# Mamba block with a mixture of experts on one core: output projection as two side projections, seed behind the gate, two dtx buffers, VectorE's side work between the two scans of a turn

## The chip, the cores and the metric

The kernel runs on one core of one Trainium2 chip. The metric is the device time of one launch in microseconds, less is better. Engines are named as in the profile: PE (TensorE), PEld (its weight loads), DVE (VectorE), ACT (ScalarE), POOL (GpSimd), SP (SyncE, which issues most DMAs).

## What is computed

For x of 8 x 1024 x 256 (float32), the output is x + mamba(xn) + moe(xn), where xn is the normalised x. Cut to what matters:

```python
# mamba, per batch row
x_ssm, x_gate = split(xn @ W_in + b_in)
x_conv = silu(causal_depthwise_conv(x_ssm, conv_w) + conv_b)       # 4 taps
Bm, Cm = split(x_conv @ W_bc + b_bc)                               # 16 states
dt = softplus(x_conv @ W_dt + b_dt);  A = -exp(A_log)
h = h * exp(dt * A) + (dt * x_conv) * B_t                          # per step, 256 x 16 states
y = sum_n(h * C_t) + x_conv * D
out = (y * silu(x_gate)) @ W_out + b_out
mamba = layernorm(out + xn) * ln_g + ln_b
# moe: top 2 of 8 experts, each  gelu(layernorm(xn @ w1 + b1) * g + b) @ w2 + b2,
# weighted, summed, + xn, layernorm
```

## The kernel before

Three stages follow one another. First (to about 299 us) x is normalised, projected and sorted by expert. Then 128 **turns** (to about 1749 us) each do two things at once: two of the 16 states of the scan over one chunk of 512 tokens, and one tile of 128 tokens of one expert's feed-forward net. 16 chunks of 8 turns (`pr` = 0 to 7) make the 128; a hardware loop runs 8 times over a pair of chunks, `half` 0 and then 1, so that every second chunk begins at the loop's back edge. At last the remaining expert tiles run, and a closing stage adds, normalises and stores.

Every engine works its own queue in the order in which the code is written, and semaphores tie the queues together. In a turn u (lines of the kernel before):

- DVE scans state 0 in two instructions (L1247, reads PSUM) and state 1 in one or two (L1256 or L1260), takes the statistics of the expert's hidden tile (L1282), multiplies state 1 by C (L1277), normalises the hidden tile (L1290), multiplies state 0 by C (L1277), and then does the side work of that turn, if there is any.
- ACT makes the decays of turn u+1: `decay0_of` half 0 (L650, behind scan 0), `decay1_of` (L656, behind scan 1), then `hidden_root` (L682, L684), then the side task's evacuation, `decay0_of` half 1 (L650), `copy_xT` (L666), `copy_y` (L672) and four GELUs (L690), with table loads between.
- PE transposes the hidden tile (L937), multiplies up for the next tile (L947, L949), spreads C (L966), does the side task (L1005), transposes the next x tile (L929), spreads C for the other state (L970), multiplies down (L957, L959) and adds up the states in psY (`add_up`, L978).
- POOL makes the two products of turn u+1 that the scans add (L536, `inflow_of`), behind both scans of turn u, and scatters an expert's output (L513).

psT is one PSUM bank that the hidden tile's transposes, the GELUs and the side tasks share in turns: a side task in turn u waits for turn u's GELUs, and the transposes of turn u+1 wait until ACT has taken the task's result.

Between two chunks psY changes hands several times. `add_up` has summed a chunk's 16 states in it. In turn 0 of the next chunk ACT copies the sum out (`copy_sum`, L734), which stands behind `hidden_root` in ACT's queue, PE transposes it back into psY (`transpose_sum`, L999), DVE multiplies by the gate into `gated` (`gate`, L1345), PE projects into psY (`project_out`, L1033), DVE adds the bias into mo_stage (`copy_mo`, L1303, in turn 1), and PE puts D times x_conv into psY (`seed`, L989), on which the next `add_up` builds.

## Time and profile before

| | us |
|---|---|
| median of 3 runs (1961.43 to 1969.56) | 1964.65 |
| profiled execution, its own time | 1966.13 |
| its span in the trace | 1964.4 |
| busy in it: PE, DVE, ACT, POOL | 1594.6, 1566.8, 1447.4, 976.1 |

The table sets the whole span's busy time beside the time; busy time says how full an engine is, not which one sets the end. The profiled execution's own time is 1.7 us over its span and 1.5 us over the median.

### The profile page before, as it was taken

The numbers are of one execution on the slowest core, as the hardware profiler recorded it, in microseconds if no ns is written. First come the engines' busy times: TensorE is split into PE (matmuls) and PEld (weight loads), VectorE is DVE, ScalarE is ACT, GpSimd is POOL, SyncE is SP. The second block draws the span as 40 slices with busy tenths as digits, with TensorE's granted clock in tenths as the row PEclk, the third lists the DMA queues.
The fourth block names the chain that finished last, engine by engine and source line by source line (L and its number), as shares of the span: only waits on it lengthen the run. The fifth ranks groups of instructions, "written<-read, shape, count | busy, mean of one in ns | idle before, by whom it ended". The sixth has DMA issues, their size and how long they took to land.

```text
span 1964.4 us, 30472 instructions
## 1 busy us (share of the span) xinstructions
PE 1594.6 (81%) x6910; PEld 1006.0 (51%) x6911; DVE 1566.8 (80%) x2546; ACT 1447.4 (74%) x2519; POOL 976.1 (50%) x563
## 2 busy tenths in 40 slices
PE   5665637897989788889888897988788888986699
PEld 4343414564556456555555564655556555553344
DVE  4544437998899799989988898899889888951797
ACT  3323336988788798969896887889698978876576
POOL 2545465655556555645654655556465546542000
PEclk9767668999989899989998998999899989999799
DMA  7965463333233333423333333334243333322894
GB/s 242 323 231 184 180 231 106 90 93 91 79 86 91 77 101 79 113 72 96 95 86 87 89 90 78 91 90 108 63 109 90 94 85 80 101 71 36 271 271 154
DMA packets 182634, 235.78 MB, mean 120 GB/s; under 512 B 45350, under 2 KB 148134, under 8 KB 182457
## 3 DMA queue, kind: packets, MB, share of 16 engines
q1 hardware_dynamic: 140828, 172.35, 28.6%
q0 software_dynamic: 26160, 36.06, 9.8%
q10 hardware_dynamic: 15472, 25.33, 3.5%
q8 instruction: 74, 1.21, 0.3%
q14 instruction: 100, 0.82, 0.1%
HBM read 149.98 MB, written 83.70 MB: 119 GB/s over the span
## 4 chain that ended last, share of the span: by engine, by line
PE 37%; DVE 26%; issue 14%; ACT 13%; another core or an unknown queue 2%; ACTq 2%; POOL 1%; DMA 1%; SPq 1%; DVEq 1%; POOLq 0%
DVE area L1247 8%; PE psX L957 6%; DVE area L1260 5%; DVE area L1256 4%; PE psH L947 4%; PE psY L978 3%; PE psT L1005 3%; DVE area L1277 3%; ACT area L656 3%; PE psY L1033 3%; PE psD L903 2%; PE psY L1111 2%; PE psY L1109 2%; PE psX L869 2%
## 5 line engine op out<-in xcount | busy, mean ns | idle before, releaser
L536 POOL TENSOR_TENSOR area<-area,more 128x1024 f32<-128x1024 f32 x258 | 604.2, 2360 | 622.1 <-DVE area L1256 334.4
L1277 DVE TENSOR_TENSOR area<-area,psD 128x1024 f32<-128x1024 f32 x256 | 311.2, 1216 | 46.0 <-PE psD L970 43.3
L947 PE MATMUL psH<-w_sb,ffn_xT 128*128 x544 | 275.5, 631 | 3.6 <-ACT ffn_xT L666 2.9
L957 PE MATMUL psX<-w_sb,h_T 128*128 x1088 | 276.5, 400 | 0.8 <-ACT y_out L672 0.8
L513 POOL DMA_INDIRECT expert_d<-y_out,meta x139 | 227.7, 1638 | 71.5 <-ACT y_out L672 45.3
L978 PE MATMUL psY<-ident,area 128*128 128x128 f32 x2048 | 250.8, 276 | 0.0
L650 ACT ACTIVATE psD<-area,A_sb 128x512 f32<-128x512 f32 x258 | 177.9, 690 | 89.5 <-DVE area L1277 63.6
L690 ACT ACTIVATE h_T<-psT,be_T,g_T 128x128 f32<-128x128 f32 x540 | 202.8, 460 | 44.9 <-PE psT L937 44.9
L957 PEld LDWEIGHTS psX<-w_sb,h_T 128*128 128x128 f32 x1088 | 218.3, 204 | 33.8 <-issue 1.1
L978 PEld LDWEIGHTS psY<-ident,area 128*128 128x128 f32 x2048 | 222.2, 141 | 15.1 <-issue 3.6
L656 ACT ACTIVATE area<-area,A_sb 128x512 f32<-128x512 f32 x258 | 171.6, 712 | 37.6 <-DVE area L1260 24.2
L505 POOL DMA_INDIRECT sorted_x<-area,place x128 | 128.0, 1000 | 142.3 <-DVE place L1225 105.4
L695 ACT ACT_TABLE_LOAD x136 | 174.5, 1283 | 2.5
L698 ACT ACT_TABLE_LOAD x135 | 173.2, 1283 | 2.5
L1247 DVE TENSOR_TENSOR_SCAN area<-psD,area 128x512 f32<-128x512 f32 x128 | 149.2, 1207 | 29.5 <-POOL area L536 26.7
L1247 DVE TENSOR_TENSOR_SCAN area<-psD,h_last,area 128x512 f32<-128x512 f32 x128 | 156.9, 1267 | 4.7 <-PE psY L978 4.5
L1260 DVE TENSOR_TENSOR_SCAN area<-area,h_last 128x512 f32<-128x512 f32 x128 | 155.8, 1258 | 0.0
L1256 DVE TENSOR_TENSOR_SCAN area<-area 128x1025 f32<-128x1025 f32 x64 | 145.1, 2267 | 0.0
L937 PE MATMUL psT<-ident,h_norm 128*128 128x128 f32 x540 | 87.3, 286 | 66.7 <-DVE h_norm L1290 37.6
L947 PEld LDWEIGHTS psH<-w_sb,ffn_xT 128*128 128x128 f32 x544 | 97.6, 200 | 82.3 <-issue 81.7
L1290 DVE TENSOR_SCALAR h_norm<-psH,hmv,hrs 128x512 f32<-128x512 f32 x135 | 108.8, 806 | 21.8 <-ACT hrs L684 21.8
L1282 DVE BATCH_NORM_STATS2 hstats<-psH 128x6 f32<-128x512 f32 x135 | 92.2, 683 | 40.2 <-PE psH L949 40.2
(181 smaller groups left out, 2537.0 us busy)
## 6 DMA issues: line engine op xcount, KB each, us to landing
more<-B_rows_d SPq DMA_DIRECT2D x130, 512.0 KB, 3.9
xin<-sorted_x SPq DMA_DIRECT2D x137, 128.0 KB
more<-ssm_d SPq DMA_DIRECT2D x18, 512.0 KB
area<-xnT_d SPq DMA_DIRECT2D x18, 512.0 KB
mamba_d<-mo_stage SPq DMA_DIRECT2D x17, 512.0 KB, 3.0
area<-L_attn_x SPq DMA_DIRECT2D x8, 1024.0 KB
xnT_d<-w_sb ACTq DMA_DIRECT2D x16, 512.0 KB, 3.6
expert_d<-area ACTq DMA_DIRECT2D x8, 1024.0 KB
```

Source lines behind the costliest of these rows:

```text
L513: pool.indirect_dma_start(out=expert_d, out_offset=bass.IndirectOffsetOnAxis(ap=meta_tok[:, slot, :], axis=0), in_=y_out[:, buf, :], in_of ...
L536: pool.tensor_tensor(inflow[:, k], dtx, B_rep[par][:, k].rearrange("p (a t) -> p a t", a=1).to_broadcast([P, KD, CHUNK]), ALU.mult).then_i ...
L650: nc.scalar.activation(decay0[hd], dt_sb[par][:, hd], ACT.Exp, scale=A_sb[:, hd, n:n + 1]).then_inc(S["exp0_done"], 1)
L656: e = nc.scalar.activation(decay[:, 0, hd], dt_sb[par][:, hd], ACT.Exp, scale=A_sb[:, hd, n:n + 1])
L690: a = nc.scalar.activation(h_T[:, buf, k, :], psT[:, k * P:(k + 1) * P], ACT.Gelu, scale=g1_T[:, bass.ds(e * KH + k, 1)], bias=be1_T[:, ba ...
L947: nc.tensor.matmul(psH[:, :], ffn_xT[:, k, :], w1_sb[:, bass.ds(e, 1), k, :].rearrange("p o h -> p (o h)"), start=(k == 0), stop=False)
L957: nc.tensor.matmul(psX[:, DIM:2 * DIM], h_T[:, buf, k, :], w2_sb[:, bass.ds(e, 1), k, :].rearrange("p o d -> p (o d)"), start=(k == 0), st ...
L978: m = nc.tensor.matmul(psY[:, q * DIM + hd * P:q * DIM + (hd + 1) * P], h_sb[:, 2 * buf + k, hd, q * P:(q + 1) * P], ident[:, :], is_trans ...
L1247: a = V.tensor_tensor_scan(h_sb[:, buf, hd], decay0[hd], inflow[:, 0, hd], 0.0 if half == 0 else h_last[:, hd, n:n + 1], ALU.mult, ALU.add)
L1256: a = V.tensor_tensor_scan(h_row[:, buf, 0:JOIN], decay_row[:, 0, 0:JOIN], inflow_row[:, 1, 0:JOIN], 0.0, ALU.mult, ALU.add)
L1260: a = V.tensor_tensor_scan(h_sb[:, buf, hd], decay[:, 0, hd], inflow[:, 1, hd], h_last[:, hd, n:n + 1], ALU.mult, ALU.add)
L1277: V.tensor_tensor(h, h, C_rep[k].rearrange("p (a t) -> p a t", a=1) .to_broadcast([P, KD, CHUNK]), ALU.mult).then_inc(S[f"hC{k}_done"], 1)
```

## The change

The table of side tasks becomes `TASKS = ["out0", "out1", "bc", "dt0", "dt1", "gate0", "gate1", None]`. The output projection goes to psT in two halves, in turns 0 and 1; its bias is added on PE by matmuls over three bfloat16 parts of b_out (`bo_rows`); ACT takes the halves to mo_stage (`take_out`) one turn later, and DVE's `copy_mo` is gone. The gate's two projections move to turns 5 and 6. `seed` waits for the gate (`y_gated`) and no longer for `copy_mo`. dtx, which `inflow_of` reads, gets a second buffer, so that `finish_dt` waits for an older product. DVE's side work stands between scan 0 and scan 1 of a turn; the two taps and the gate that were interleaved in turn 0 are one convolution between the scans, and the gate behind everything else. The residue (`bc_residue`, L1325) goes from the end of turn 3 to turn 4, and `bc_lowest` (L1331) from the end of turn 4 to turn 5.

```diff
-TASKS = [None, "gate0", "bc", "dt0", "dt1", "gate1", None, None]
+TASKS = ["out0", "out1", "bc", "dt0", "dt1", "gate0", "gate1", None]
...
-                        if pr == 2:
+                        if pr == TASKS.index("out1") + 2:
                             store_mamba(c)
...
+            def take_out(c, j, src):
+
+                act.wait_ge(S["out_ready"], 2 * c + j + 1)
+                nc.scalar.activation(mo_stage[:, j * CHUNK:(j + 1) * CHUNK], src, ACT.Copy).then_inc(S["mo_copied"], 1)
...
                         if pr == 0:
                             copy_sum(c)
+                        elif pr <= 2:
+                            take_out(c, pr - 1, psT[:, :])
                         elif TASKS[pr - 1] is not None:
                             take(TASKS[pr - 1], g, ahead)
...
+                if u == MAMBA_TURNS:
+                    for j in range(2):
+                        take_out(CHUNKS, j, psY[:, j * CHUNK:(j + 1) * CHUNK])
...
                 if c is not None:
-                    pe.wait_ge(S["mo_copied"], c + 1)
+                    pe.wait_ge(S["y_gated"], c + 1)
...
-            def project_out(c):
+            def project_out(c, j, dst):
 
                 pe.wait_ge(S["y_gated"], c + 1)
-                for q in range(TPC):
+                for i in range(2):
+                    q, v = 2 * j + i, dst[:, i * DIM:(i + 1) * DIM]
                     for k in range(KD):
-                        m = nc.tensor.matmul(psY[:, q * DIM:(q + 1) * DIM], gated[:, k, q * P:(q + 1) * P], W_out_sb[:, k, :],
-                                             start=(k == 0), stop=(k == KD - 1))
+                        nc.tensor.matmul(v, gated[:, k, q * P:(q + 1) * P], W_out_sb[:, k, :], start=(k == 0), stop=False)
+                    m = nc.tensor.matmul(v, ones_bf[:, :], bo_rows[:, :], start=False, stop=True)
                 m.then_inc(S["out_ready"], 1)
...
                         spread_C0(u + 1, state[0], par, g)
-                        if pr == 0:
-                            project_out(c)
                         if TASKS[pr] is not None:
                             pe.wait_ge(S["gelu_done"], u + 1 + 1)
+                        if pr < 2:
+                            project_out(c, pr, psT[:, :])
+                        elif TASKS[pr] is not None:
                             task(TASKS[pr], g)
...
-                dve.wait_ge(S["dbx_done"], g * STATE + 2)
-                V.tensor_tensor(dtx, dt_sb[par], x_conv, ALU.mult).then_inc(S["dtx_ready"], 1)
+                if not isinstance(g, int):
+                    dve.wait_ge(S["dbx_done"], (g - 1) * STATE + 2)
+                V.tensor_tensor(dtx[par], dt_sb[par], x_conv, ALU.mult).then_inc(S["dtx_ready"], 1)
...
                             scan0_of(u, pr * 2, half)
+                            if pr <= CONV_TURN:
+                                convolve(g, pr)
+                            if pr == CONV_TURN:
+                                pad_left(half == 0)
+                            if pr == BC_TAKEN + 1:
+                                bc_residue(g, ahead)
+                            if pr == BC_TAKEN + 2:
+                                bc_lowest(g, ahead)
+                            if pr == DT_TAKEN + 1:
+                                finish_dt(g, ahead)
                             scan1_of(u, pr * 2 + 1, half)
                             if half == 0:
                                 keep_last(u, pr * 2)
                             hidden_stats(u)
-                            if pr == 1:
-                                copy_mo(c)
                             times_C(u, pr * 2 + 1, 1, half)
                             hidden_norm(u)
                             times_C(u, pr * 2, 0, half)
-                            if pr == CONV_TURN - 1:
-                                convolve(g, 0, range(0, 2))
+                            if pr == 0:
                                 gate(c, ahead)
-                                convolve(g, 0, range(2, TAPS))
...
```

Outside the turns, b_out is loaded, split into three bfloat16 parts and stored and read back beside the other biases (one more small DMA each way on SP's queue), and its broadcast load on ACT's queue is gone.

Three places show how the queues change. On DVE, turn 0 of a chunk with `half` 0, from scan 0 on (the scans print as SCALAR_TENSOR_TENSOR of 128x512 and 128x1025). Before:

```order
L1247 SCALAR_TENSOR_TENSOR area<-psD,area 128x512
L1254 REGISTER_ALU
L1256 SCALAR_TENSOR_TENSOR area<-area 128x1025
L1267 REGISTER_ALU
L1269 COPY h_last<-area 128x2x2
L1282 BN_STATS hstats<-psH 128x6
```

After:

```order
L1266 SCALAR_TENSOR_TENSOR area<-psD,area 128x512
L1321 ISA
L1325 TENSOR_SCALAR more<-more,conv_w_sb,conv_b_sb 128x512
L74 ISA
L1328 SCALAR_TENSOR_TENSOR more<-more,conv_w_sb 128x512
L74 REGISTER_ALU
L1328 SCALAR_TENSOR_TENSOR more<-more,conv_w_sb 128x512
L74 REGISTER_ALU
L1328 SCALAR_TENSOR_TENSOR more<-more,conv_w_sb 128x512
L1273 REGISTER_ALU
L1275 SCALAR_TENSOR_TENSOR area<-area 128x1025
L1286 REGISTER_ALU
```

The four instructions of the convolution now stand ahead of scan 1, so ahead of the statistics and of all that waits for either.

On PE, turn 0, from the bias of the up product on. Before:

```order
L949 MATMUL psH<-b_rows,ones_bf 128x512
L966 MATMUL psD<-more,pick 128x512
L1030 REGISTER_ALU
L1033 MATMUL psY<-W_out_sb,more 128x256 x8
L923 REGISTER_ALU
L929 MATMUL psX<-ident,xin 128x128 x2
L970 MATMUL psD<-more,pick 128x512
```

After:

```order
L964 MATMUL psH<-b_rows,ones_bf 128x512
L981 MATMUL psD<-more,pick 128x512
L1046 REGISTER_ALU
L1050 MATMUL psT<-W_out_sb,more 128x256 x2
L1051 MATMUL psT<-bo_rows,ones_bf 128x256
L1050 MATMUL psT<-W_out_sb,more 128x256 x2
L1051 MATMUL psT<-bo_rows,ones_bf 128x256
L938 REGISTER_ALU
L944 MATMUL psX<-ident,xin 128x128 x2
L985 MATMUL psD<-more,pick 128x512
```

Half of the projection has left turn 0, two bias products have come, and the target is psT, not psY; turn 1 has the same four rows where one of the gate's projections stood.

On DVE, turn 6 of the same chunk, from the last product with C of turn 5 on, after the change:

```order
L1296 TENSOR_TENSOR area<-area,psD 128x2x512
L1263 ISA
L1265 REGISTER_ALU
L1266 SCALAR_TENSOR_TENSOR area<-psD,area 128x512
L1265 REGISTER_ALU
L1266 SCALAR_TENSOR_TENSOR area<-psD,area 128x512
L1348 TENSOR_TENSOR area<-area,more 128x1024
L74 REGISTER_ALU
L1351 ISA
L1352 TENSOR_TENSOR area<-area 128x1024
L1273 REGISTER_ALU
L1275 SCALAR_TENSOR_TENSOR area<-area 128x1025
```

The two products of `finish_dt` (L1336 and L1339 before, L1348 and L1352 now) stood behind the last product with C of turn 6 and now stand ahead of its second scan.

## Rows read from the trace of the kernel before

**Rows 1.** The 128 turns as one stretch: busy us, granted clock, DMA share, GB/s

```profile
299.00:1749.00 1450.00, 1250.61 (x5820) 810.16 (x5821) 1295.50 (x1520) 1212.14 (x2065) 813.22 (x386) 0.95 0.34 89
```

**Rows 2.** Chain that ended last, 1116 to 1153 us (start, us, what)

```profile
1116.72 2.45 DVE area L1247 x2
1119.17 2.37 DVE area L1260 x2
...
1123.22 1.01 ACT mo_stage L734
...
1124.28 1.97 PE psY L999 x8
...
1133.21 3.46 PE psY L1033 x16
...
1138.83 0.21 PE psX L959
...
1145.56 1.72 PE psT L1005 x4
...
1149.66 1.91 PE psY L978 x16
```

**Rows 3.** Same chain, 1030 to 1046 us: a chunk at the back edge

```profile
1035.52 3.94 issue
```

**Rows 4.** Timeline of DVE: a convolution with nothing in its way

```profile
1052.75 0.54 DVE L1313 TENSOR_SCALAR more<-more,conv_w_sb,conv_b_sb 128x512 f32<-128x512 f32 x1
1053.33 2.33 DVE L1316 SCALAR_TENSOR_TENSOR more<-more,conv_w_sb 128x512 f32<-128x512 f32 x3
```

**Rows 5.** Timeline of ACT: the GELUs of turn 0, `half` 1

```profile
1132.14 1.50 ACT L690 ACTIVATE h_T<-psT,be_T,g_T 128x128 f32<-128x128 f32 x4
```

**Rows 6.** Timeline of ACT, turns 4 and 5 of both halves (idle before, releaser)

```profile
1079.32 1.34 ACT L656 ACTIVATE area<-area,A_sb 128x512 f32<-128x512 f32 x2 [0.65 <-DVE area L1256]
...
1089.64 1.34 ACT L656 ACTIVATE area<-area,A_sb 128x512 f32<-128x512 f32 x2 [0.18 <-DVE area L1256]
...
1167.79 1.33 ACT L656 ACTIVATE area<-area,A_sb 128x512 f32<-128x512 f32 x2 [1.09 <-DVE area L1260]
...
1178.39 1.33 ACT L656 ACTIVATE area<-area,A_sb 128x512 f32<-128x512 f32 x2 [0.47 <-DVE area L1260]
```

**Rows 7.** Timelines of DVE and POOL, turns 3 and 4, `half` 1

```profile
1157.79 4.69 POOL L536 TENSOR_TENSOR area<-area,more 128x1024 f32<-128x1024 f32 x2 [2.55 <-DVE area L1260]
...
1161.41 1.62 DVE L1325 TENSOR_TENSOR more<-more 96x512 f32<-96x512 f32 x1
...
1172.83 0.68 DVE L1331 TENSOR_TENSOR more<-more 32x512 bf16<-32x512 f32 x1 [1.22 <-ACT more L724]
```

**Rows 8.** Timelines of DVE and ACT, turns 6 and 7, `half` 0

```profile
1102.66 1.22 DVE L1277 TENSOR_TENSOR area<-area,psD 128x1024 f32<-128x1024 f32 x1 [3.06 <-PE psD L970]
...
1105.65 1.22 DVE L1336 TENSOR_TENSOR area<-area,more 128x1024 f32<-128x1024 f32 x1
...
1103.92 0.69 ACT L650 ACTIVATE psD<-area,A_sb 128x512 f32<-128x512 f32 x1 [1.01 <-DVE area L1277]
...
1114.61 0.20 ACT L684 ACTIVATE hrs<-hln 128x1 f32<-128x1 f32 x1
...
1114.87 0.81 DVE L1290 TENSOR_SCALAR h_norm<-psH,hmv,hrs 128x512 f32<-128x512 f32 x1
```

**Rows 9.** Timeline of PE: turn 0 of two chunks, both `half` 1

```profile
1133.05 3.62 PE L1033 MATMUL psY<-W_out_sb,more 128*128 128x256 f32 x16
...
1305.90 1.09 PE L999 MATMUL psY<-ident,mo_stage 128*128 128x128 f32 x8 [3.30 <-ACT mo_stage L734]
...
1312.00 3.62 PE L1033 MATMUL psY<-W_out_sb,more 128*128 128x256 f32 x16
```

**Rows 10.** Timelines of DVE and PE behind the last of the 128 turns

```profile
1757.47 1.22 DVE L1303 TENSOR_TENSOR mo_stage<-psY,b_out_rep 128x1024 f32<-128x1024 f32 x1 [4.37 <-PE psY L1033]
...
1760.98 0.66 PE L937 MATMUL psT<-ident,h_norm 128*128 128x128 f32 x4 [3.55 <-DVE h_norm L1290]
```

More of the change, by code:

```diff
@@ L171, in build_program @@
         x_conv = scan_area.take(KD, CHUNK)
-        dtx = scan_area.take(KD, CHUNK)
+        dtx = [scan_area.take(KD, CHUNK)]
         gate_silu = [scan_area.take(KD, CHUNK)]
@@ L177, in build_program @@
         gate_silu.append(scan_area.take(KD, CHUNK))
+        dtx.append(scan_area.take(KD, CHUNK))
         dt_sb.append(scan_area.take(KD, CHUNK))
@@ L527, in _, with inflow_of @@
                 pool.memset(v[:, :, CHUNK:CHUNK + 1], 0.0).then_inc(S["join_zero"], 1)
-            def inflow_of(v, n, k, g, chunk):
+            def inflow_of(v, n, k, g, chunk, dtx):
                 par = n // 2 % 2
@@ L539, in _ @@
             for k in range(2):
-                inflow_of(0, k, k, 0, 0)
+                inflow_of(0, k, k, 0, 0, dtx[0])
             with pool.Fori(0, BATCH) as b:
@@ L546, in _ @@
                         chunk = c + (pr + 1) // PAIRS
-                        inflow_of(u + 1, (pr * 2 + 2) % STATE, 0, c + 1, chunk)
+                        given = dtx[half if pr < PAIRS - 1 else 1 - half]
+                        inflow_of(u + 1, (pr * 2 + 2) % STATE, 0, c + 1, chunk, given)
                         y_at_hand(u - 1)
-                        inflow_of(u + 1, (pr * 2 + 3) % STATE, 1, c + 1, chunk)
+                        inflow_of(u + 1, (pr * 2 + 3) % STATE, 1, c + 1, chunk, given)
                         scatter_y((pr - 1 - LAG) % RING, (pr - 1) % 2)
@@ L1090, in _ @@
                             add_up(u, pr % 2)
-            project_out(CHUNKS)
+            for j in range(2):
+                project_out(CHUNKS, j, psY[:, j * CHUNK:(j + 1) * CHUNK])
             for u in range(MAMBA_TURNS, FFN_TURNS):
@@ L1422, in _ @@
             gate(CHUNKS, 1)
-            copy_mo(CHUNKS)
             with dve.Fori(MAMBA_TURNS, FFN_TURNS) as u:
```

43 lines of the change are left out of this document (16 added, 27 removed).

## The prediction

> **What bounds the kernel now.** I read the stretches first. In the 128 turns DVE is busy 1295.5 of 1450 us and ACT 1212.1 [rows 1], so no engine is full. The table cannot say which wait ends last; that needs the chain of waits. A chunk of `half` 1 starts with its first scan at 1116.72. The chain runs DVE scan 0, DVE scan 1, ACT's `decay1_of` and `hidden_root`, ACT's `copy_sum` at 1123.22, and `transpose_sum` at 1124.28; from there it stays on PE without a gap, through `project_out`, `seed`, `add_up`, the whole of turn 1 and the end of its `add_up` at 1151.57 [rows 2]. So the first third of a chunk is set by one thing: when DVE finishes scan 1 of turn 0, and how much PE does after it. In a chunk of `half` 0 the chain is the same, with a 3.94 us gap on PE at the loop's back edge [rows 3].
>
> From turn 2 on, ACT is nearly full. Its waits there are small: for scan 1 in turns 4 and 5, 0.65 and 0.18 us in `half` 0, 1.09 and 0.47 us in `half` 1 [rows 6], and about 1 us in turn 6 for the product with C [rows 8]. Everything that DVE waits for in turns 4 to 6 comes behind ACT: 1.22 us for ACT's L724 before `bc_lowest` [rows 7] and 3.06 us for PE's L970 in turn 6 [rows 8], which stands behind a side task that waits for GELUs. In turn 7 ACT writes hrs at 1114.61 to 1114.81 and DVE's normalisation, L1290, starts at 1114.87 [rows 8]: it had no slack to ACT.
>
> **The change part by part**, for one chunk, as a shift of the chain against before.
>
> 1. *Convolution ahead of scan 1 in turn 0.* It costs 0.54 + 2.33 = 2.87 us [rows 4]. Before, it stood behind the last product with C and delayed only the next scan 0. Now `scan1_done` of turn 0 comes 2.87 us later. Queued behind it: on ACT `decay1_of`, `hidden_root` (which also waits for the statistics) and `copy_sum`; on PE `transpose_sum`, which is next in PE's queue and already waits 3.30 us [rows 9]. PE has nothing else to do there. So **+2.87**, all on the chain.
> 2. *Half of the projection leaves turn 0, the bias comes.* 3.46 us of `project_out` [rows 2] become 1.73 plus two bias products of 0.21 us each; a product of three partitions by 256 columns takes 0.21 us on the chain (L959) [rows 2]. 2.15 against 3.46: **-1.31**.
> 3. *The new wait for the GELUs.* psT is shared, so out0 in turn 0 waits for turn 0's GELUs. In `half` 1 those end at 1132.14 + 1.50 = 1133.64 [rows 5], where `project_out` started at 1133.05 [rows 9]; both move with PE's multiply down before them, so the gap stays: **+0.5** with the semaphore (L1033's predecessor ends at 1133.2 on the chain [rows 2]). In `half` 0 the back edge puts PE later than ACT: 0.
> 4. *out1 in the place of gate0 in turn 1.* 2.15 for 1.72 us [rows 2]: **+0.43** in `half` 1, where `add_up` of turn 1 ends the chain. In `half` 0 `add_up` of turn 1 is not on that path, since ACT is the later one there: 0, with +0.43 as the other end.
> 5. *The seed without `copy_mo`, and `copy_mo` gone.* `seed` followed the multiply down without a gap, so PE gains 0. DVE loses 17 instructions of 1.22 us [rows 10] and the waits before them, but in turn 1 it waits for PE all the same: the next product with C needs PE's L970, which is behind out0.
> 6. *Residue and `bc_lowest`.* In turn 3 the residue took 1.62 us, to 1163.03, because POOL's product ran until 1162.48 [rows 7]. The like instruction of 512 columns, `bc_lowest`, took 0.68 [rows 7], and I take that for the residue behind scan 0 of turn 4, where POOL has finished. So scan 1 of turn 4 comes up to 0.94 us sooner, and ACT's wait for it shrinks by 0.94 (`half` 1) or 0.65 (`half` 0, all of it). `bc_lowest` a turn later no longer waits 1.22 us, which frees ACT's wait in turn 5, 0.47 or 0.18 [rows 6]. Together **-1.41** and **-0.83**. If POOL were still in the way, 0 of the 0.94.
> 7. *`finish_dt` ahead of scan 1 in turn 6.* Its 1.22 + 1.22 us [rows 8] fit into the 3.06 us that DVE waits there. DVE reaches turn 7 some 2.4 us sooner, and gets nothing for it: ACT's GELUs, the gate's SiLU and two table loads run through to hrs at 1114.81 [rows 8]. **0**; up to -2.44 if ACT gave way. The second dtx buffer removes a wait that the trace does not show: 0.
> 8. *gate1 in turn 6, its evacuation in turn 7.* PE's 1.72 us lie where PE waited for scan 0 of turn 7. ACT's evacuation, as long as others of 128x512 (0.69, L650 [rows 8]), comes behind `hidden_root` of turn 7, and ACT then waits for scan 1 of the next chunk anyway, longer than before: 0. The evacuation of out0 falls in ACT's wait of turn 1, and that of out1 takes gate0's place: 0.
>
> The sum is 2.87 - 1.31 - 0.83 = +0.73 for `half` 0 and 2.87 - 1.31 + 0.5 + 0.43 - 1.41 = +1.08 for `half` 1, 14.5 us for 8 of each.
>
> 9. *PE's clock.* With 3.30 us of idleness the transposes took 1.97 us in one chunk and 1.09 in another, and from the transposes to `project_out` it was 8.77 us (1124.28 to 1133.05) or 6.10 (1305.90 to 1312.00) [rows 2, 9]: the first ran at the lower level, 1.2 GHz, the second at 2.4. Two of the eight chunks of `half` 1 were fast. The idleness grows to about 6.2 us (3.30 + 2.87), so I take these two as slow, at 2.67 each if all of it passes through and 1 if part is absorbed: **+3.7** for both. For the other chunks, 0 as the value taken, 2.67 each as the upper end.
> 10. *The end.* Behind the last turn DVE's statistics waited for `copy_mo` (1757.47), and PE's next transposes started at 1760.98 [rows 10]. Now they need only PE's own projection, which ended just before 1757.47, with four biases of 0.21 us, until about 1758.3: -2.7. ACT's two evacuations of 0.69 come back in: +1.4. **-1.3**.
>
> The loads of b_out run ahead of or beside other loads; 0. All in all 14.5 + 3.7 - 1.3 = **+16.9 us**. The trace is of an execution of 1966.13 us (a span of 1964.4 and 1.7 around it), so the sum gives 1983.0 for it; the median of the runs shown is 1.5 us lower, 1964.65, and gives 1981.6. I say 1982, which is 0.9% slower.
>
> **Two rules of the Trainium skill against rows.** First POOL and DVE. The row: the residue ended 0.55 us after POOL's product, and took 1.62 us where its like took 0.68 [rows 7]. The Trainium skill (SBUF — State Buffer, "Who interferes with whom") says that DVE and GpSimd lock a shared port pair for a whole instruction and the loser blocks. The trace agrees. By that rule the other side instructions gain too, most of all the first convolution tap, but they are not on the path where they stood.
>
> Second PE's clock. The row: the same transposes at 1.97 or 1.09 us after the same 3.30 us wait [rows 2, 9]. The Trainium skill (TensorE: Matmul & The Clock Gate, "HAM oscillation — how this bites in real kernels") warns that an idle spell between bursts of matmuls makes each burst start at the lower clock. It speaks against this change, which makes that spell longer in every chunk; by it the time would be the 2000 to 2019 us of the second rival below, by the rows the 1982 of the sum.
>
> **The rivals.**
>
> *Faster: DVE, not ACT, sets turns 6 and 7.* Then `finish_dt` inside the wait brings the next chunk forward by its 2.44 us, 39 us over 16 chunks: 1982 - 39 = 1943. For it: DVE is the busiest engine of the turns [rows 1], and `copy_mo` with its waits (4.37 us in one place [rows 10]) is gone from it. Against it: L1290 follows ACT's hrs by 0.06 us [rows 8]. It decides once ACT can be 1.1 us earlier in each chunk; ACT's own waits in turn 6 of about 1.0 us could just give that. 0.23.
>
> *Slower still: the clock.* If the longer spell keeps PE at 1.2 GHz beyond the two products that were slow already, each of the other 14 chunks pays up to 2.67 us more, 37 us: 2019; half of it, 2000. 0.14.
>
> *No change: the shift is absorbed.* The two fast chunks show that PE's chain can be 2.67 us shorter while the chunk gains less than that, so part of a delay may vanish as well. If 1 us of the 2.87 vanishes in each chunk, the sum is +1: 1966. 0.17.
>
> *The forecast*, 8 to 27 us over: 0.46.
>
> **How the numbers follow.** About 0.5% (9.8 us) is what a measurement of this kernel can tell from no change. Faster is the first rival, 0.23; within it the third, 0.17; slower the forecast and the clock, 0.60. The likeliest case alone reaches from 1972 to 1992. The range leaves out the deep end of the faster rival and the far end of the clock: 1946 to 2002.
>
> **What would show it.** In the changed kernel PE's wait before `transpose_sum` is about 6 us instead of 3.3 in `half` 1, and ACT's `decay1_of` in turn 0 waits some 2.5 us for DVE's scan 1. The convolution in turn 0 takes 2.9 us. PE's out0 waits about 0.5 us for the GELUs in `half` 1. In turns 1 and 2 DVE waits for L970's successor, about 2.5 us a time. The residue takes 0.7 us. In turn 6 DVE's wait for C is under 1 us, and in turn 7 it waits 1.5 to 2 us for hrs: if it does not, step 7 is wrong and the first rival holds. The first scans of two chunks stand about 1 us further apart than before. I am wrong at step 1 if `copy_sum` starts less than 9 us after the chunk's first scan.

## The result and the profile after

The changed kernel takes 2005.47 us, the median of 4 runs (2003.07 to 2012.63), beside 1966.37 us (1961.43 to 1969.56) for the kernel before in the same session. The ratio is 1.0203 with a 95% interval of 1.0179 to 1.0227: 39 us slower. The prediction said slower, 1982 us, +17. The direction was right and the size was less than half of what came; 2005 also lies above the range, 1946 to 2002. The profiled execution has a span of 2004.0 us.

The 128 turns as one stretch, the row that answers to [rows 1] (columns as there: PE, PEld, DVE, ACT, POOL busy, granted clock, DMA share, GB/s):

```profile
295.00:1784.00 1489.00, 1280.32 (x5891) 818.49 (x5891) 1263.54 (x1504) 1226.35 (x2098) 804.49 (x387) 0.93 0.34 87
```

DVE is busy 32 us less in the turns and the turns last 39 us longer. So DVE's work is not what sets them: something waits more. What DVE waits for, from the view of waits over the whole program (us in total, times, longest):

```profile
DVE area L1266 <- PE psY L993: 74.7, 55, 2.7
DVE h_norm L1309 <- ACT hrs L689: 67.0, 39, 9.9
```

Scan 0 (L1266) waits 74.7 us for PE's `add_up` (L993), where the kernel before waited 6.9, and the normalisation 67.0 us for ACT's hrs, where it was 21.8. So the delay comes to DVE from PE and ACT. Where it comes from shows in one chunk of `half` 1. The timeline of ACT in turn 0 (compare [rows 2]; lines have moved: `decay1_of` L661, `copy_sum` L744):

```profile
1134.91 0.69 ACT L655 ACTIVATE psD<-area,A_sb 128x512 f32<-128x512 f32 x1
1138.50 1.34 ACT L661 ACTIVATE area<-area,A_sb 128x512 f32<-128x512 f32 x2 [2.90 <-DVE area L1279]
...
1140.16 1.01 ACT L744 ACTIVATE mo_stage<-psY 128x1024 f32<-128x1024 f32 x1
```

The timeline of PE in turns 0 and 1 of that chunk (compare [rows 9]):

```profile
1132.78 1.97 PE L993 MATMUL psY<-ident,area 128*128 128x128 f32 x16
...
1141.22 1.97 PE L1014 MATMUL psY<-ident,mo_stage 128*128 128x128 f32 x8 [5.83 <-ACT mo_stage L744]
1142.98 3.49 PE L972 MATMUL psX<-w_sb,h_T 128*128 x8
...
1150.39 1.13 PE L1050 MATMUL psT<-W_out_sb,more 128*128 128x256 f32 x4 [0.48 <-ACT h_T L695]
...
1155.46 2.05 PE L1004 MATMUL psY<-diagD,area 128*128 128x128 f32 x16
1157.35 1.91 PE L993 MATMUL psY<-ident,area 128*128 128x128 f32 x16
```

And the timeline of DVE from the start of the chunk to the start of the next:

```profile
1130.84 2.45 DVE L1266 TENSOR_TENSOR_SCAN area<-psD,h_last,area 128x512 f32<-128x512 f32 x2
1133.21 0.52 DVE L1325 TENSOR_SCALAR more<-more,conv_w_sb,conv_b_sb 128x512 f32<-128x512 f32 x1
1133.76 2.33 DVE L1328 SCALAR_TENSOR_TENSOR more<-more,conv_w_sb 128x512 f32<-128x512 f32 x3
1136.01 2.45 DVE L1279 TENSOR_TENSOR_SCAN area<-area,h_last 128x512 f32<-128x512 f32 x2
...
1159.48 2.46 DVE L1266 TENSOR_TENSOR_SCAN area<-psD,h_last,area 128x512 f32<-128x512 f32 x2 [2.71 <-PE psY L993]
...
1167.74 0.81 DVE L1309 TENSOR_SCALAR h_norm<-psH,hmv,hrs 128x512 f32<-128x512 f32 x1 [1.42 <-ACT hrs L689]
...
1181.21 0.67 DVE L1337 TENSOR_TENSOR more<-more 96x512 f32<-96x512 f32 x1
...
1211.65 2.46 DVE L1266 TENSOR_TENSOR_SCAN area<-psD,h_last,area 128x512 f32<-128x512 f32 x2 [1.06 <-PE psY L993]
...
1219.62 0.81 DVE L1309 TENSOR_SCALAR h_norm<-psH,hmv,hrs 128x512 f32<-128x512 f32 x1 [1.15 <-ACT hrs L689]
```

Read them in this order. DVE puts the convolution between its scans, so scan 1 ends 2.9 us later; ACT sits idle for 2.90 us before `decay1_of`; `copy_sum`, whose input PE's `add_up` has left at 1134.75 (1132.78 + 1.97), starts at 1140.16, 9.32 us after the chunk's first scan (6.50 before, [rows 2]); PE waits 5.83 us for it, not 3.30 [rows 9], and runs the transposes at the lower of its two clock levels (1.97 us); `add_up` of turn 0 ends at 1159.26 (1157.35 + 1.91), and scan 0 of turn 2 waits 2.71 us for exactly that. The rest of the chunk follows with waits of 0.6 to 1.4 us for `add_up` and hrs.

A second, separate loss is behind the turns. The timeline of PE in the second tile there, and what SyncE's queue waited for in 1780 to 1806 us:

```profile
1801.18 0.69 PE L944 MATMUL psX<-ident,xin 128*128 128x128 f32 x2 [5.72 <-DMA meta<-sorted_x]
```

```profile
SPq L391 <- ACT mo_stage L728: 21.9, 1, 21.9
```

L391 is `store_mamba(CHUNKS)`. It stands ahead of the remaining `load_tile` issues in SyncE's queue, and now waits for ACT's `take_out`, which stands behind a GELU; a tile load queued behind it comes late, and PE waits 5.72 us for it. The store stood in the same place before, and waited for DVE's `copy_mo` (what SyncE's queue waited for in 1740 to 1770 us of the kernel before):

```profile
SPq L387 <- DVE mo_stage L1303: 19.3, 1, 19.3
```

But the load behind it was issued 9.1 us after PE's last group of `transpose_sum` began (1759.89 and 1750.75), and is now issued 14.0 us after it (1798.70 and 1784.72). Before, PE did not wait for the tile.

The time of a turn in each kernel, worked out from the timeline of DVE as the distance between the first scans of successive turns, median over the chunks of one `half` (of `half` 1 the first seven, since the last has no turn behind it); "turns" is from the first scan of turn 0 to that of turn 127:

| kernel | half | t0 | t1 | t2 | t3 | t4 | t5 | t6 | t7 | turns |
|---|---|---|---|---|---|---|---|---|---|---|
| before | 0 | 13.0 | 19.0 | 9.4 | 9.8 | 10.3 | 8.9 | 14.0 | 8.6 | 1437.5 |
| | 1 | 13.2 | 12.6 | 9.0 | 10.1 | 10.6 | 8.9 | 13.0 | 9.9 | |
| after | 0 | 13.2 | 19.2 | 9.8 | 9.2 | 9.2 | 10.6 | 11.9 | 10.1 | 1473.3 |
| | 1 | 13.5 | 15.1 | 10.1 | 9.2 | 9.2 | 10.9 | 12.7 | 11.5 | |
| e1 (side work behind) | 0 | 13.0 | 17.4 | 9.8 | 9.8 | 10.3 | 8.9 | 12.8 | 8.6 | 1415.4 |
| | 1 | 13.2 | 12.3 | 8.6 | 10.1 | 10.6 | 8.9 | 13.1 | 9.9 | |
| e9 (copy_sum early) | 0 | 12.5 | 15.3 | 9.8 | 9.2 | 9.2 | 10.6 | 11.9 | 10.1 | 1402.4 |
| | 1 | 12.5 | 11.5 | 10.5 | 9.2 | 9.2 | 10.9 | 11.1 | 12.0 | |

The median length of a whole chunk rises by 0.7 us in `half` 0, from 93.2 to 93.8, and by 4.1 in `half` 1, from 88.1 to 92.3. So most of the 35.8 us of the turns is of `half` 1's chunks. Ahead of the first scan the changed kernel is 4.2 us quicker (295.6 for 299.8). That is not shown to be a gain of the change: e1 and e3 have the same code there and take 302.2 and 301.6. From the first scan of turn 127 on, the changed kernel is 8 us slower, about the late tile; 35.8 - 4.2 + 8 = 39.6, the difference of the two spans.

### The profile page after: what moved, and what is told of

The parts are those of the page before. It is cut to its first block and busy times, and to the rows that moved or that the text cites. A ratio compares the mean times of both kernels' runs of the same rounds, so it can differ in the third digit from the quotient of the medians.

```text
span 2004.0 us, 30665 instructions
## 1 busy us (share of the span) xinstructions
PE 1622.9 (81%) x6978; PEld 1011.7 (50%) x6979; DVE 1533.8 (77%) x2529; ACT 1461.6 (73%) x2553; POOL 966.9 (48%) x563
## 5 line engine op out<-in xcount | busy, mean ns | idle before, releaser
L972 PE MATMUL psX<-w_sb,h_T 128*128 x1088 | 282.9, 406 | 0.8 <-ACT y_out L677 0.8
L517 POOL DMA_INDIRECT expert_d<-y_out,meta x139 | 218.5, 1572 | 78.9 <-ACT y_out L677 52.9
L993 PE MATMUL psY<-ident,area 128*128 128x128 f32 x2048 | 250.8, 276 | 0.0
L972 PEld LDWEIGHTS psX<-w_sb,h_T 128*128 128x128 f32 x1088 | 225.2, 209 | 34.6 <-issue 0.9
L661 ACT ACTIVATE area<-area,A_sb 128x512 f32<-128x512 f32 x258 | 171.4, 711 | 81.8 <-DVE area L1279 44.1
L993 PEld LDWEIGHTS psY<-ident,area 128*128 128x128 f32 x2048 | 222.2, 141 | 15.1 <-issue 3.6
L1266 DVE TENSOR_TENSOR_SCAN area<-psD,area 128x512 f32<-128x512 f32 x128 | 149.3, 1208 | 63.5 <-PE psY L993 36.2
L1266 DVE TENSOR_TENSOR_SCAN area<-psD,h_last,area 128x512 f32<-128x512 f32 x128 | 157.0, 1268 | 38.5 <-PE psY L993 38.5
L1279 DVE TENSOR_TENSOR_SCAN area<-area,h_last 128x512 f32<-128x512 f32 x128 | 156.7, 1265 | 0.3
L952 PE MATMUL psT<-ident,h_norm 128*128 128x128 f32 x540 | 86.8, 285 | 48.7 <-issue 27.7
L671 ACT ACTIVATE ffn_xT<-psX 128x256 f32<-128x256 f32 x136 | 51.4, 378 | 99.8 <-issue 79.0
```

The lines of the kernel that those rows point to most:

```text
L517: pool.indirect_dma_start(out=expert_d, out_offset=bass.IndirectOffsetOnAxis(ap=meta_tok[:, slot, :], axis=0), in_=y_out[:, buf, :], in_of ...
L661: e = nc.scalar.activation(decay[:, 0, hd], dt_sb[par][:, hd], ACT.Exp, scale=A_sb[:, hd, n:n + 1])
L972: nc.tensor.matmul(psX[:, DIM:2 * DIM], h_T[:, buf, k, :], w2_sb[:, bass.ds(e, 1), k, :].rearrange("p o d -> p (o d)"), start=(k == 0), st ...
L993: m = nc.tensor.matmul(psY[:, q * DIM + hd * P:q * DIM + (hd + 1) * P], h_sb[:, 2 * buf + k, hd, q * P:(q + 1) * P], ident[:, :], is_trans ...
L1266: a = V.tensor_tensor_scan(h_sb[:, buf, hd], decay0[hd], inflow[:, 0, hd], 0.0 if half == 0 else h_last[:, hd, n:n + 1], ALU.mult, ALU.add)
```

## The experiments

All ratios below are against the kernel before, each run beside it on the same chip; 0.1% is 2 us. Twelve kernels ran.

### First four: is it the place of VectorE's work, or the new table?

**e1.** The changed kernel with VectorE's side work behind the C multiplications, as before; table, projection in halves, seed and dtx buffers stay.

```
 scan0_of(u, pr * 2, half)
-if pr <= CONV_TURN:
-    convolve(g, pr)
...
 times_C(u, pr * 2, 0, half)
-if pr == 0:
+if pr == CONV_TURN - 1:
+    convolve(g, 0, range(0, 2))
     gate(c, ahead)
+    convolve(g, 0, range(2, TAPS))
+if pr == CONV_TURN:
+    convolve(g, 1)
+    pad_left(half == 0)
+if pr == BC_TAKEN:
+    bc_residue(g, ahead)
...
```

> The kernel after with VectorE's side work (both convolutions, residue, bc_lowest, finish_dt) put back behind the C multiplications, where the kernel before has it; the table of side projections, the output projection in two halves, the seed behind the gate and the two dtx buffers stay. Theory P (the place of the side work costs: in turn 0 the 2.87 us convolution delays decay1_of, copy_sum, the projection and add_up, which in half 1 holds the scans of turns 2 and 3): about 30 of the 39 us come back, 1972 to 1980; the 8 us of the late tile load behind the turns stay. Rival T (the new table costs: GELU waits, another side projection in turns 1, 5 and 6): the time stays at 1995 or above.

Measured: 1954.17 us, ratio 0.9914 [0.9897, 0.9931]. More than the whole loss comes back: 57 us by the ratios (1.0203 - 0.9914, on 1970). The new table is not a cost at all; with the old places it makes the kernel 0.9% faster, tail and all. The rival T is out; theory P named the right place, and its 30 us were too few.

**e2.** Only turn 0's convolution is put back, round the gate; the other side work stays between the scans.

> The kernel after with only the convolution of turn 0 put back behind the C multiplications, round the gate; all other side work stays between the scans. Theory P in its narrow form (this one place carries the loss, about 1.5 to 2.5 us in each of 8 to 16 chunks): 1975 to 1985. Theory P in its wide form (finish_dt, residue and bc_lowest between the scans cost as well in turns 3 to 6): 1985 to 1995. Rival T: 2000 or above.

Measured: 1963.3 us, 0.9969 [0.9954, 0.9985]. This one place carries 2.34%, 46 us, of the 57. It gave more than even the narrow form expected (1975 to 1985).

**e3.** The store of the last chunk's output behind three tile loads.

```
-            store_mamba(CHUNKS)
             for u in range(MAMBA_TURNS, FFN_TURNS):
                 load_tile(u + 2, (u + 2) % RING)
+                if u == MAMBA_TURNS + 2:
+                    store_mamba(CHUNKS)
```

> The kernel after with SyncE's store of the last chunk's output put behind three tile loads of the part behind the turns, not ahead of them. Theory Q (the store waits for ScalarE's two copies, which stand behind a GELU, and the tile loads are queued behind it on SyncE: TensorE waits 5.7 us for a tile once): 1995 to 2000. Rival: the closing part would be held by something else anyway, 2003 to 2007.

Measured: 2002.13 us, 1.016 [1.0147, 1.0173]: 0.43% or 8 us less than the changed kernel. That is 2 us over the range expected and 1 under the rival's. The mechanism shows in its timeline of PE: the transposes of the same tile follow their predecessor with no wait.

```profile
1799.70 0.39 PE L965 MATMUL psH<-b_rows,ones_bf 3*128 x1
1800.02 0.44 PE L945 MATMUL psX<-ident,xin 128*128 128x128 f32 x2
```

The intervals of the two ratios just fail to overlap, so the size is known only roughly; e5 measures it again. In the traces the stretch from the first scan of turn 127 on is 6.6 us shorter (228.4 for 235.0).

**e4.** The other corner: the kernel before, with its own table, and only the places changed (`finish_dt` stays behind).

```
 scan0_of(u, pr * 2, half)
+if pr <= CONV_TURN:
+    convolve(g, pr)
...
+if pr == BC_TAKEN + 1:
+    bc_residue(g, ahead)
+if pr == BC_TAKEN + 2:
+    bc_lowest(g, ahead)
 scan1_of(u, pr * 2 + 1, half)
```

> The kernel before with VectorE's convolutions, residue and bc_lowest put between the two scans of a turn, and nothing else of the change (finish_dt stays behind the C multiplications, since with one dtx buffer it can't stand ahead of scan 1; table, output projection in one piece, seed and copy_mo as before). Theory P: the loss comes with the place, 1985 to 1998. Rival T: 1962 to 1970.

Measured: 2003.17 us, 1.0168 [1.0155, 1.0181]. The places alone, without anything else of the change, cost 33 us: a little over the upper end that was expected. PE's waits for `copy_sum` are as long as in the changed kernel, 6.1 us in `half` 1, although the table is the old one.

### Second four: what each of the other places costs

All start from e1. **e5** adds the mended tail of e3. **e6** moves only `bc_residue` and `bc_lowest` between the scans, **e7** only `finish_dt`, **e8** only the second convolution with `pad_left`. Each of the three has its own of these lines alone:

```
 scan0_of(u, pr * 2, half)
+if pr == BC_TAKEN + 1:
+    bc_residue(g, ahead)
+if pr == BC_TAKEN + 2:
+    bc_lowest(g, ahead)
+if pr == DT_TAKEN + 1:
+    finish_dt(g, ahead)
+if pr == CONV_TURN:
+    convolve(g, 1)
+    pad_left(half == 0)
 scan1_of(u, pr * 2 + 1, half)
```

> The first experiment's kernel (new table, side work back behind the C multiplications) with the third one's change as well (SyncE's last store behind three tile loads). The two losses stand in different parts of the program, so they should add: 1954 less 8, 1944 to 1949. If the wait for the tile only hid something else once the turns are faster: 1952 to 1956.

Measured: 1937.18 us, 0.9855 [0.9832, 0.9878]; 0.59% or 12 us below e1, and 7 us below the range expected. The traces put 8.7 of them behind the turns (225.8 us from the first scan of turn 127 on, for 234.5), and 8.2 into the turns, where the two kernels do not differ: there `transpose_sum` ran at the lower clock level in one chunk of `half` 1 in e1 and in none in e5. The tail's loss adds to the other, as far as these intervals tell. Against the kernel before, the rest of the change (table, halves, seed behind the gate, no `copy_mo`) with its tail mended is a gain of 1.45%, 29 us.

> The fifth kernel's relative without the mended tail: the first experiment's kernel with only bc_residue and bc_lowest put between the scans, each one turn on, where they no longer meet GpSimd and ScalarE's copy. The recorded step 6 (the moved waits are gained, 1.41 and 0.83 us per chunk): 1954 less 18, 1934 to 1940. Rival G (the gain of turns 3 and 4, about 0.9 us each, is given back in turn 5, where TensorE then holds the scan and residue has slid onto the path): 1950 to 1960.

Measured: 1948.32 us, 0.9902 [0.9883, 0.992]. Against e1's 0.9914 that is 2 us, inside the intervals: rival G, 2 us under its range. The waits are gained and lost again. The timeline of DVE in turns 4 to 6 of a chunk of `half` 1 in e6:

```profile
1144.15 0.66 DVE L1337 TENSOR_TENSOR more<-more 96x512 f32<-96x512 f32 x1
...
1153.52 0.68 DVE L1343 TENSOR_TENSOR more<-more 32x512 bf16<-32x512 f32 x1
...
1159.63 1.22 DVE L1296 TENSOR_TENSOR area<-area,psD 128x1024 f32<-128x1024 f32 x1 [2.13 <-PE psD L985]
...
1163.58 2.46 DVE L1266 TENSOR_TENSOR_SCAN area<-psD,h_last,area 128x512 f32<-128x512 f32 x2 [0.88 <-PE psY L993]
```

The residue takes 0.66 us and `bc_lowest` no longer waits, as predicted; turns 3 and 4 are 1.0 and 1.4 us shorter than in e1. Then DVE waits 2.13 us for PE's `spread_C1` and 0.88 for `add_up`, and turn 5 is 12.5 us long where e1's is 8.9. In PE's timeline of the same turn stands why:

```profile
1155.41 3.68 PE L1020 MATMUL psT<-area,W_dt_sb 128*128 128x512 f32 x4 [1.63 <-ACT h_T L695]
```

DVE has run ahead, but PE's side task waits for ACT's GELUs, and runs at the lower clock level. In e1 the same task of the same turn waited as long and ran at the higher:

```profile
1162.54 1.98 PE L1020 MATMUL psT<-area,W_dt_sb 128*128 128x512 f32 x4 [1.62 <-ACT h_T L695]
```

So of the 3.6 us by which turn 5 is longer, 1.7 are the clock of this one task. Turn 6 then gives 1.1 back. In `half` 0 it is the same: over the eight chunks turns 3 and 4 are 14.0 us shorter than in e1 and turn 5 is 12.3 longer.

> The first experiment's kernel with only finish_dt put between the scans of turn 6. The recorded step 7 (nothing, or up to 2.44 us per chunk gained, as VectorE waited there for the scan's other inputs): 1930 to 1955. Rival P (2.4 us of work ahead of scan 1 delay decay1_of and the next turn's sum as the convolution does; part of it shows in turn 7): 1957 to 1975.

Measured: 1960.71 us, 0.9959 [0.9936, 0.9981]: 0.45%, 9 us over e1, in the range of rival P and not in that of step 7. In `half` 1 turn 6 gets shorter and turn 7 as much longer (11.1 and 12.0, where e1 has 13.1 and 9.9), since DVE now waits for hrs in turn 7. The timeline of DVE in e7:

```profile
1195.27 0.81 DVE L1309 TENSOR_SCALAR h_norm<-psH,hmv,hrs 128x512 f32<-128x512 f32 x1 [1.92 <-ACT hrs L689]
```

In `half` 0 the two turns together grow from 21.4 to 22.8 us, but turn 1 shrinks, and a whole chunk grows by only 0.3. In `half` 1 turns 2 and 5 grow, by 0.9 and 1.7 us, though nothing was moved in them: in turn 5 the task of W_dt again takes 3.50 us at the lower level, behind a wait of 1.63. The profiled execution took 1965.9 us, 5 more than the median; its turns are 14.1 us longer than e1's, 11.9 of them in `half` 1.

> The first experiment's kernel with only the second convolution and pad_left put between the scans of turn 1. Rival P (scan 1 and ScalarE's decay1_of come 2.9 us later in turn 1 too, and the sum of turn 1 then holds a scan of turn 2 in half 1): 1960 to 1975. Rival S (turn 1 has slack, since its GELU and norm come late anyway; what is added is absorbed): 1948 to 1958.

Measured: 1970.07 us, 1.0006 [0.9991, 1.002]: 0.92%, 18 us over e1. This place was in no step of the prediction. The path begins as in turn 0: ACT's work behind `decay1_of` comes late. The timeline of ACT in turn 1 of a chunk of `half` 1 in e8 (in e1 the same wait is 1.66 us):

```profile
1132.18 1.34 ACT L661 ACTIVATE area<-area,A_sb 128x512 f32<-128x512 f32 x2 [4.56 <-DVE area L1279]
```

And the timeline of PE in turns 1 and 2 of that chunk:

```profile
1134.98 0.63 PE L952 MATMUL psT<-ident,h_norm 128*128 128x128 f32 x4 [0.59 <-ACT mo_stage L728]
...
1138.54 1.13 PE L1050 MATMUL psT<-W_out_sb,more 128*128 128x256 f32 x4 [0.48 <-ACT h_T L695]
```

PE's transposes wait for `take_out`, the take of out0 that ACT does behind `decay1_of` and `hidden_root` of turn 1. Then GELU and hrs of turn 2 are late, and turn 2 lasts 10.5 us instead of 8.6. Turn 1 itself is 0.8 us shorter (11.5 for 12.3), since the first instruction of the convolution takes 0.52 us between the scans and took 1.34 behind the product in e1, where it was on DVE's path to the next scan. The rest is elsewhere: turn 6 of `half` 1 lasts 14.5 us instead of 13.1, though nothing was moved in it. The timeline of PE there, first in e8, then in e1, shows the same wait and another clock level:

```profile
1181.17 2.94 PE L1020 MATMUL psT<-area,W_in_sb 128*128 128x512 f32 x4 [2.53 <-ACT h_T L695]
```

```profile
1174.11 1.98 PE L1020 MATMUL psT<-area,W_in_sb 128*128 128x512 f32 x4 [2.53 <-ACT h_T L695]
```

Summed over the chunks, turns 1 and 2 have 10.6 of the 19.4 us by which the turns of e8's profiled execution are longer than e1's, and turns 5 to 7 have 8.8.

e6, e7 and e8 sum to -2 + 9 + 18 = 25 us, and e2, which has all three, is only 0.55% or 11 us above e1: they do not add. Which of them overlap was not taken apart.

### Last four: the path itself

**e9.** The changed kernel, VectorE's order untouched. ACT's `copy_sum` needs nothing from `decay1_of`; it only stood behind it in the queue.

```
 decay0_of(u + 1, 0, state[0], g, par)
+if pr == 0:
+    copy_sum(c)
 decay1_of(u + 1, state[1], par)
 hidden_root(u)
-if pr == 0:
-    copy_sum(c)
...
```

> The kernel after with ScalarE's copy_sum in turn 0 moved ahead of decay1_of, which waits for scan 1 (and so for the convolution); VectorE's order is not touched. The path that my step 1 names (convolution, scan 1, decay1_of, hidden_root, copy_sum, transpose_sum): with copy_sum taken off it, most of the convolution's 48 us come back, 1955 to 1975, and TensorE's wait before transpose_sum falls from 5.8 to about 1 us. Rival H (the delay reaches the turn by the hidden norm, GELU and scan 1 themselves, not by the sum): 1995 or above.

Measured: 1936.53 us, 0.9824 [0.9785, 0.9863]. Moving one ScalarE copy gains 3.8% against the changed kernel, 75 us, more than was expected (1955 to 1975) and more than undoing all the places. The view of one line, the transposes that wait for the copy, before and after the move (total us, times), first in the changed kernel, then in e9:

```profile
  ACT mo_stage L744: 204.7, 33
```

```profile
  ACT mo_stage L744: 67.3, 32
```

and in the kernel before:

```profile
  ACT mo_stage L734: 123.8, 33
```

In e9's timeline of PE the transposes run at the higher clock level behind a short wait, although the convolution still stands between the scans:

```profile
1095.22 1.09 PE L1014 MATMUL psY<-ident,mo_stage 128*128 128x128 f32 x8 [1.20 <-ACT mo_stage L744]
```

So the delay reached the turn through `copy_sum`. The theory that the norm and GELU pass it on (H) expected 1995 or above. DVE's waits say the same: those of scan 0 for `add_up` fall from 74.7 to 48.5 us, while those for hrs stay, 70.4 for 67.0, and so do not account for it.

How much of the gain is the clock has an upper bound in PE's busy time between the first scans of turns 0 and 127. The matmuls are the same in the changed kernel, e1 and e9, and take 1265.9, 1238.6 and 1238.1 us. So the clock can have at most some 28 of the 75 us (an estimate: it takes all of PE's longer work as lying on the path); the rest is waiting.

**e10.** e5 with `copy_sum` early too.

> The fifth kernel (new table, side work behind, mended tail, 1937) with copy_sum ahead of decay1_of as well. TensorE waits 3.3 us for the copy there once per chunk; if the path by copy_sum sets the turn also in this order, 0.7 to 2 us per chunk are gained: 1905 to 1926. Rival (in this order VectorE sets turn 0, and the copy only delays decay1_of by its 1 us): 1935 to 1950.

Measured: 1923.92 us, 0.9773 [0.974, 0.9806]. 0.8%, 16 us below e5. The two traces show only 2 us of that: the profiled execution of e5 took 4 us less than its median and that of e10 7 us more. Between the first scans of turns 0 and 127 e10 takes 1403.9 us and e9 takes 1402.4: with the copy off the path, these traces show no difference between side work between the scans and behind. What is left between e9 and e10 is the tail, 237.0 and 225.5 us.

**e11.** Two of the four steps of turn 0's convolution between the scans, two behind the gate.

> The kernel after with two of the four steps of turn 0's convolution between the scans (1.3 us) and two behind the gate. If the loss is proportional to the work ahead of scan 1, it lies between the kernel after and the second experiment: about 1980 to 1990. If there is slack that the first part of it uses up: 1963 to 1972. If any work there costs the same (a missed slot): 2000 or above.

Measured: 1981.8 us, 1.0067 [1.0043, 1.009]. With none ahead the ratio is 0.9969 (e2), with all four 1.0203: the first half costs 1.0% and the second 1.4%. There is no slack that the first part would use up. PE's waits for the copy sum to 154.7 us, between 121.8 (e2) and 204.7.

**e12.** e10 with `bc_residue` and `bc_lowest` between the scans.

> The tenth kernel with bc_residue and bc_lowest between the scans. Rival G of the sixth experiment (gain of turns 3 and 4 given back in turn 5): within 5 us of the tenth kernel. The recorded step 6: 15 to 18 below it.

Measured: 1926.16 us, 0.9786 [0.975, 0.9822]; no difference from e10. Again nothing of the 15 to 18 us of step 6. e10 and e12 are the fastest of the series, 2.3 and 2.1% below the kernel before.

## Why the prediction was right in sign and wrong in size

By its own steps, in us for the whole program (16 chunks), worked out from differences of the ratios on 1970 us:

| step | said | measured | from |
|---|---|---|---|
| 1, convolution of turn 0 | +46 | +46 | after - e2 |
| 2 to 5, halves, waits, seed, `copy_mo`; 9, clock, for these | -14 | -29 | e5 - before |
| 6, residue and `bc_lowest` | -18 | -2 | e6 - e1 |
| (none), convolution of turn 1 | 0 | +18 alone | e8 - e1 |
| 7, `finish_dt` | 0 | +9 alone | e7 - e1 |
| those three together | -18 | +11 | e2 - e1 |
| 9, clock | +4 | in the others | |
| 10, the end | -1 | +12 (e1 - e5), +8 (after - e3) | |
| sum | +17 | +40 | |

The four differences 46 + 11 + 12 - 29 lead from the kernel before to the changed one by way of e5, e1 and e2, so that they sum to the whole by themselves; what they tell is how it divides. The -29 holds the end of the program as step 10 saw it: with the store out of the way it takes 1.3 us less in e5's trace than in that of the kernel before, what step 10 said.

The 23 us between 17 and 40 are, by the rows of the table: 29 of the three places that step 6, step 7 and no step stood for (11 in place of -18), 13 of step 10 (12 in place of -1), less 15 that steps 2 to 5 gave beyond the 14 said and the 4 of the clock.

**Step 1 was right**, in its chain and in its size. Every link that it names stands in the rows: [2.90 <-DVE area L1279] before `decay1_of`, `copy_sum` at 9.32 us, 5.83 us before `transpose_sum`. e9 shows the chain by cutting it, e11 that the loss grows with the work. Summed over the chunks, turns 0 and 1 are 20.7 us longer than in e2 in `half` 0 and 24.9 in `half` 1, 2.6 and 3.1 us per chunk where 2.87 was said. The clock is in it too, so that the close agreement of 46 with 16 times 2.87 is in part luck: in `half` 1 4 of the 8 groups of these transposes took 1.97 us in e2, and all 8 in the changed kernel. But PE is busy only 7.2 us more in the turns (1265.9 for 1258.7) for the same matmuls, so at most about 7 of the 46 us are the clock (an estimate, as above).

**Step 6 failed, and it is the largest miss of a written step.** Both its observations came true: the residue fell from 1.62 to 0.67 us, and `bc_lowest` waits no more. The error is to count an instruction's shorter time as a shorter chunk. Turns 3 and 4 became 2 to 2.4 us shorter in `half` 1 and turn 5 two or more longer, in the changed kernel and in e6: the next thing that ends last there is PE's side task behind ACT's GELUs, at the lower clock level besides. The prediction did not ask what ends last once these waits are gone.

**A step is missing.** The prediction costed the convolution in turn 0 and did not cost the same move in turn 1. It costs 18 us by itself, and by the trace about half of that is the same mechanism: ACT's `decay1_of` is queued ahead of `take_out` and the GELUs, so the convolution between the scans delays them. The other half is in turns 5 to 7, most of it in turn 6 of `half` 1, where PE's clock level differs; why it does stays open. The prediction also held that a faster first convolution tap would gain nothing, as it was not on the path; in turn 1 of `half` 1 it was, and gained 0.8 us.

**Step 7 held in `half` 1 only, and is not where most of e7's loss lies.** In `half` 1 of e7 turns 6 and 7 together last 23.1 us and in e1 23.0, the 0 that it said, with DVE waiting for hrs in turn 7 as it said. In `half` 0 they last 1.4 us more in the median, 8.4 us summed over the chunks: turn 7 starts behind a wait of 1.67 us for `add_up`, in a turn in which PE's W_in task took 2.46 us for 1.98 in e5. But turn 1 of `half` 0 is 5.6 us shorter in sum, and most of the loss, 10.9 of 14.1 us, is in turns 2 and 5 of `half` 1, which have no part of step 7 in them; PE's clock level is what differs in the row of turn 5, and turn 2 was not followed up. The faster rival is out as a forecast: e7 was slower, not faster. Its premise was half right, since in `half` 0 DVE's `finish_dt` did run up to the first scan of turn 7 in the kernel before; once it was moved, PE's `add_up` came last.

**Step 10 failed on a queue.** It counted ACT's two copies and PE's four biases, but not SyncE, where the store that waits for the second copy stands ahead of a tile load. It cost 8 to 12 us by the ratios, 6.6 to 8.7 by the stretches behind the turns.

**Steps 2 to 5 were too cautious: step 5 in one half, and the clock was on the wrong side.** Step 3's wait is there, 0.48 us; the half projection takes 2.55 us (1150.39 to 1152.94) where 2.15 was said. By these two alone the gain would have been smaller than said. Summed over the chunks, though, the turns of e5 are 18.8 us shorter than before in `half` 0, where 10.5 were said, and 11.5 in `half` 1, where 3.0 were.

In `half` 0, 11.8 of the 18.8 are in turn 1, where step 5 put `copy_mo` at nothing. The timeline of DVE in turn 1 of a chunk of `half` 0, first before (start of the turn at 1036.54), then in e5 (1018.59):

```profile
1048.63 1.22 DVE L1303 TENSOR_TENSOR mo_stage<-psY,b_out_rep 128x1024 f32<-128x1024 f32 x1 [3.18 <-PE psY L1033]
1049.78 1.21 DVE L1277 TENSOR_TENSOR area<-area,psD 128x1024 f32<-128x1024 f32 x1
```

```profile
1030.21 1.22 DVE L1297 TENSOR_TENSOR area<-area,psD 128x1024 f32<-128x1024 f32 x1 [2.41 <-PE psD L986]
```

From the product with C on, DVE runs without a gap to the next scan in both kernels. The product starts 13.24 us into the turn before and 11.62 in e5. Of these 1.6 us, 0.9 are PE's spread of C, which ends earlier (12.40 and 11.51 us into the turn), and the rest is `copy_mo`, which had stood between the spread and the product. Another 8.8 us are in turn 6, where PE's W_in task took 2.99 us before and 1.98 in e5, behind nearly the same wait (2.15 and 2.23 us). Turn 2 gives 3.0 us back.

In `half` 1 the clock fills the gap. e5, with PE's wait before the transposes as long as before (3.29 us), has the transposes of all 8 chunks at the higher level (1.09 us), where the kernel before had 6 of the 8 at the lower. Its two chunks at the higher level last 87.0 and 86.8 us, as e5's do (86.9), and the other five that are complete 89.0 on average. Six chunks at 2 us each are 12 us, an estimate that covers all of the 11.5: at the same level nothing shows of the 3 us said. So step 9 had the clock on the wrong side, and its 2.67 us for a chunk come out as about 2. Step 9 took the wait for the cause of the low level: by the same wait, both levels occur. What PE did before differs too, as PE's side tasks of turns 1 and 5 to 7 have moved, but which of these lifts the clock was not tried; it stays open.

**The slower rival, the clock.** The measured time lies in its 2000 to 2019 us, but it does not carry the loss. It was right that all 8 groups of `half` 1 would run at the lower level. Yet with the same matmuls PE is busy only 27 us more in the changed kernel's turns than in e1's, of 57 us, and e9 took the loss away by moving one copy.

**What would show it**, point by point. Right: PE's 6 us (5.83); ACT's 2.5 (2.90); the convolution's 2.9; out0's 0.5 (0.48); residue 0.7 (0.67); turn 6's wait for C under 1 us (0.47); `copy_sum` at 9 us or later (9.32). Roughly: turn 7's wait for hrs, 1.15 us where 1.5 to 2 was said. Wrong: DVE was to wait 2.5 us for L970's successor in turns 1 and 2; the waits are 0.83 us in turn 1, and in turn 2 the 2.71 us are for turn 0's `add_up`, ahead of scan 0. The prediction's chain for `half` 1 ended at the `add_up` of turn 1, which is one turn later. And chunks were to stand 1 us further apart; in `half` 0 they stand 0.7, in `half` 1 4.1.

The Trainium skill (PSUM — Partial Sum Buffer, "Engine vs sequencer instructions") says that the queues of ScalarE, VectorE and GpSimd are strict FIFO. The trace agrees: `copy_sum` had its input at 1134.75 and started at 1140.16, behind `decay1_of`'s wait of 2.90 us and its work. By that rule a delay on one engine costs whatever independent work is queued behind the first instruction that waits for it. That sentence does not name SyncE's queue; there the rows show the same, a tile load issued at 1798.70 behind the store of 1797.52 and its wait of 21.9 us.

The same skill's warning on idle spells (TensorE: Matmul & The Clock Gate, "HAM oscillation — how this bites in real kernels") fits the changed kernel, where the waits of 5.82 us in `half` 1 all led to the lower level, and e9, where those of 1.20 us all led to the higher. Between them the rows go both ways: behind 3.3 us the lower in 6 of 8 before, the higher in 7 of 8 in e1 and in 8 of 8 in e5.

## What to carry to other kernels

Work put in front of an instruction is paid by everyone who waits for that instruction, and then by everything queued behind them. List, for each waiting engine, what independent work stands behind the wait, in every turn where the move is made and in the DMA queues too. Often the better change is there: here one copy moved ahead of a wait was worth 75 us, and undoing the whole rearrangement of VectorE 57.

A gain on an engine that then waits a turn later is not a gain: before a shortened instruction or a vanished wait is subtracted from the time, name what ends last in the next turn.

An edit of many parts needs its parts measured apart. The table and the halves were worth -29 us, the places +57 and the late store +12; the sum of +40 hides all three.

## What the runs showed of the hardware

TensorE's clock level is not told by the last idle spell alone. After a wait of 3.3 us for the same copy in `half` 1, the transposes took 1.97 us (1.2 GHz) in 6 of 8 chunks of the kernel before, and 1.09 us (2.4 GHz) in all 8 of e5; the task of W_dt, behind the same wait of 1.62 or 1.63 us, took 1.98 us in e1 and 3.68 in e6; and the task of W_in, behind 2.53 us in both, took 1.98 us in e1 and 2.94 in e8. The mean granted clock of the 128 turns went from 0.95 (before) to 0.93 (changed), 0.97 (e5 and e9). With the same matmuls, PE's busy time in the turns lay between 1225.4 us (e5) and 1265.9 (changed). So a change of a few microseconds in a chunk's waits came together with another clock level of products elsewhere in the chunk, and a comparison of two such kernels holds both.

An instruction of VectorE took longer while GpSimd's product ran. The residue of 96x512 took 1.62 us and ended 0.55 us after the product before the change, and took 0.66 us in e6 and 0.67 in the changed kernel one turn later, where GpSimd's product had ended. The first instruction of turn 1's convolution took 1.34 us in e1, ending 0.28 us after GpSimd's product, and 0.52 us in e8, where GpSimd was idle.
